# Mixture-of-experts combine stage folded into the row pipeline of the attention that follows it

## The edit

The stage `combine` and its barrier are gone. Its steps (`index`, `gather`, `turn_in`, `gate_up`, `down`, `sum`, `normE`, `scaleE`) become two more stages at the head of the row pipeline of `conv_attention`, which now has five stages and a ring of four; the normed row stays on the chip. The shared expert's transposes and products use the PSUM bank `p_t`, in which the attention turns its probabilities. Gathered rows and the input row lie in the space of the later stage's output weights, whose load moves to the end. Keys and values keep one buffer each in place of two. The splitting of `W_pack` moves into the first sixteen turns of `experts`, whose result ring `ys` goes from sixteen buffers to four. The diff is cut: the removed `combine` is as shown above, and in `conv_attention` steps without a change of work are left out.

```diff
-class SplitWeights(Weights):
+class LateWeights(Weights):
+    def start_wo(self, eng):
+        eng.dma_start(self.wo[:, :, :], self.wo_src).then_inc(self.wo_loaded, 16)
+    def wait_wo(self, eng):
+        eng.wait_ge(self.wo_loaded, 16)
+class SplitWeights(LateWeights):
...
-def experts(nc, sems, const, x_in, token_at, weights, slot_y):
+def experts(nc, sems, const, x_in, token_at, weights, ahead, slot_y):
+    YBUF = 4
...
-        order = [(5, "down", 0), (1, "turn", 0), (3, "turn_h", 0), (2, "gate_up", 0)]
+        ahead.begin_split(sems, sb)
+        order = [(5, "down", 0), (1, "turn", 0), (3, "turn_h", 0), (2, "gate_up", 0), (2, "split", 0), (1, "raw", 0)]
...
-            def step(name, k, t, buf, times):
-                if name == "turn" and t >= NBUF:
-                    sp.wait_ge(y_full.sem, y_full.at(t - NBUF, 1))
-                    weights.load(sp, t, buf)
-
-            run_turns(sp, step)
+            EARLY = 4
+            for t in range(TURNS):
+                if t < NB:
+                    ahead.split_load(sp, t, t % 2)
+                if EARLY <= t < EARLY + TURNS - NBUF:
+                    sp.wait_ge(y_full.sem, y_full.at(t - EARLY, 1))
+                    weights.load(sp, t - EARLY + NBUF, (t - EARLY) % NBUF)
...
+                if name == "split" and isinstance(t, int) and t < NB:
+                    ahead.split_act(act, t)
...
-                    if not first_use(times):
-                        dve.wait_ge(stored[buf], 16 * times)
-                    dve.tensor_copy(ys[:, buf].rearrange("p e d -> p (e d)"), p_y[two][0:CAP, :])\
+                    if not first_use(times) or buf >= YBUF:
+                        dve.wait_ge(stored[buf % YBUF], 16 * (NBUF // YBUF * times + buf // YBUF))
+                    dve.tensor_copy(ys[:, buf % YBUF].rearrange("p e d -> p (e d)"), p_y[two][0:CAP, :])\
                        .then_inc(y_ready.sem, 1)
+                if name == "split" and isinstance(t, int) and t < NB:
+                    ahead.split_dve(dve, t, t % 2, t // 2)
...
 def conv_attention(...)
         order = [
-            (3, "turn_p", 3), (2, "turn", 5), (3, "out", 1), (3, "mix", 3), (2, "turn", 6), (3, "out", 2),
-            (2, "turn", 7), (3, "out", 3), (2, "score", 0), (1, "turn_x", 0), (3, "norm", 0),
...
+            (1, "index", 0), (2, "sum", 0), (5, "turn_p", 3), (2, "turn_in", 0), (1, "gather", 0), (2, "sum", 1), (2, "sum", 2), (4, "turn", 5), (5, "out", 1), (5, "mix", 3), (2, "sum", 3), (4, "turn", 6), (2, "sum", 4), (2, "gate_up", 0), (5, "out", 2),
+            (4, "turn", 7), (2, "down", 0), (5, "out", 3), (2, "sum", 5), (4, "score", 0), (3, "turn_x", 0), (5, "norm", 0),
+            (4, "softmax", 0), (4, "score", 1), (3, "project", 0), (2, "normE", 0), (5, "scale", 0), (4, "softmax", 1),
+            (4, "normalise", 0), (3, "project", 1), (3, "project", 2), (4, "score", 2), (3, "turn", 0),
+            (4, "normalise", 1), (4, "softmax", 2), (4, "turn_p", 0), (2, "scaleE", 0), (3, "project", 3), (3, "turn", 1),
...
 TensorE:
+                if name == "turn_in":
+                    pe.wait_ge(xin_loaded[ring], 16 * (half + 1))
+                    pe.wait_ge(p_turned_out.sem, p_turned_out.at(b - 3, G))
+                    pe.wait_ge(yE_ready.sem, yE_ready.at(b - 1, 1))
+                    for t in range(KD):
+                        ins = pe.transpose(p_t[:, t * P:(t + 1) * P], xin[:, ring, t * P:(t + 1) * P],
+                                           const["ident"][:, :])
+                    ins.then_inc(xin_turned.sem, 1)
+                if name == "gate_up":
+                    pe.wait_ge(xinT_out.sem, xinT_out.at(b, 1))
+                    for m, w in enumerate((wg, wu)):
+                        for t in range(KD):
+                            ins = pe.matmul(p_t[0:F_MOE, m * P:(m + 1) * P], w[:, t, :], xinT[:, t, :],
+                                            start=(t == 0), stop=(t == KD - 1))
+                    ins.then_inc(gu_full.sem, 1)
+                if name == "down":
+                    pe.wait_ge(h_ready.sem, h_ready.at(b, 1))
+                    pe.matmul(p_t[:, 0:D], hE[:, :], wd[:, :], start=True, stop=True).then_inc(yE_full.sem, 1)
                 if name == "turn_x":
-                    pe.wait_ge(x_loaded[par], 16 * (half + 1))
+                    pe.wait_ge(x_ready.sem, x_ready.at(b, 1))
...
 ScalarE:
-            ahead.start(act)
+            weights.start(act)
+                if name == "turn_x" and isinstance(b, int) and b == 0:
+                    weights.start_wo(act)
+                if name == "turn_x" and isinstance(b, int) and b == 1:
+                    ahead.start(act)
...
 GpSimd:
+                if name == "gather":
+                    pool.wait_ge(at_ready.sem, at_ready.at(b, 1))
+                    pool.wait_ge(summed.sem, summed.at(b - 2, TOPK))
+                    apart(pool, const)
+                    for j in range(TOPK):
+                        pool.indirect_dma_start(
+                            out=rows[:, par % 2, j, :], out_offset=None, in_=slot_y,
+                            in_offset=bass.IndirectOffsetOnAxis(rows_at[:, par % 2, j:j + 1], 0))\
+                            .then_inc(gathered[par % 2], 16)
...
 VectorE:
+                if name == "sum":
+                    if k == 0:
+                        dve.wait_ge(gathered[par], 16 * TOPK * (2 * half + ring // 2 + 1))
+                        dve.wait_ge(xin_loaded[ring], 16 * (half + 1))
+                        dve.wait_ge(x_ready.sem, x_ready.at(b - 1, 1))
+                    else:
+                        dve.wait_ge(summed.sem, summed.at(b, k))
+                    dve.scalar_tensor_tensor(
+                        out=acc[:, :], in0=rows[:, par, k, :],
...
+                if name == "normE":
+                    link = Chain(dve, normE_chain, b)
+                    dve.wait_ge(yE_full.sem, yE_full.at(b, 1))
+                    dve.wait_ge(summed.sem, summed.at(b, TOPK))
...
+                    dve.tensor_tensor(acc[:, :], p_t[:, 0:D], acc[:, :], ALU.add).then_inc(yE_ready.sem, 1)
+                    dve.wait_ge(yE_ready.sem, yE_ready.at(b, 1))
+                    norm_stats(dve, link, const, acc[:, :], statsE[:, :], mvE).then_inc(varE_ready.sem, 1)
+                if name == "scaleE":
+                    dve.wait_ge(rstdE_ready.sem, rstdE_ready.at(b, 1))
...
+                    dve.tensor_scalar(xs[:, ring, :], acc[:, :], mvE[:, 0:1], mvE[:, 3:4], ALU.subtract, ALU.mult)\
+                       .then_inc(x_ready.sem, 1)
```

More of the change, by code:

```diff
@@ L1025, in experts @@
         loaded = [sems(f"D_x_loaded{n}") for n in range(NBUF)]
-        stored = [sems(f"D_stored{n}") for n in range(NBUF)]
+        stored = [sems(f"D_stored{n}") for n in range(YBUF)]
         turned, turned_out = ev("turned"), ev("turned_out")
@@ L1138, in _ @@
         def _(dve):
-            for e in (h_ready, y_ready):
+            for e in (ahead.halves, h_ready, y_ready):
                 e.credit(dve)
@@ L1356, in conv_weights, with conv_attention @@
     t.load(t.rope[:, 1].rearrange("p c d -> p (c d)"), rope_k)
-    t.load(t.wo[:, :, :], w_o.rearrange("(h d) n -> d h n", d=P))
+    t.wo_src = w_o.rearrange("(h d) n -> d h n", d=P)
     return t
-def conv_attention(nc, sems, const, x_in, weights, ahead, x_out):
+def conv_attention(nc, sems, const, x_in, slot_y, slot_of, weight_of, ws_gate, ws_up, ws_down, weights, ahead,
+                   x_out):
     NH, NKV, HD = 16, 8, P
@@ L1373, in conv_attention @@
     G = NH // 4
+    RING = 4
     with ExitStack() as ctx:
@@ L1387, in conv_attention @@
         band = sb("band", [P, 2, NKV, P])
-        xs = sb("xs", [P, 2, D])
-        xres = sb("xres", [P, 2, D])
+        wg = sb("wg", [P, KD, F_MOE])
+        wu = sb("wu", [P, KD, F_MOE])
+        wd = sb("wd", [F_MOE, D])
+        rows_at = sb("rows_at", [P, 2, TOPK], U32)
+        xinT = sb("xinT", [P, KD, P])
+        gate = sb("gate", [F_MOE, P])
+        hE = sb("hE", [F_MOE, P])
+        acc = sb("acc", [P, D])
+        statsE = sb("statsE", [P, 6])
+        mvE = sb("mvE", [P, 4])
+        xs = sb("xs", [P, RING, D])
         x_masked = sb("x_masked", [P, KD, P])
@@ L1397, in conv_attention @@
         qT = sb("qT", [P, 2, NQ, U])
-        kT = sb("kT", [P, 2, NKV, P])
-        v = sb("v", [P, 2, NKV, HD])
+        kT = sb("kT", [P, NKV, P])
+        v = sb("v", [P, NKV, HD])
+        rows = ahead.wo[:, 0:2 * TOPK, :].rearrange("p (r k) n -> p r k n", r=2)
+        xin = ahead.wo[:, 2 * TOPK:2 * TOPK + RING, :]
         nmax = sb("nmax", [P, 2, 4])
@@ L1419, in conv_attention @@
         s_band = sems("F_bands_ready")
-        x_loaded = [sems("F_x_loaded0"), sems("F_x_loaded1")]
-        res_loaded = [sems("F_residual_loaded0"), sems("F_residual_loaded1")]
+        s_ws = sems("F_shared_weights_loaded")
+        at_ready = ev("rows_at_ready")
+        xin_loaded = [sems(f"F_xin_loaded{n}") for n in range(RING)]
```

(137 more changed lines are left out.)

207 lines of the change are left out of this document (29 added, 178 removed).

## What the kernel has to compute

```python
# layer 0, feed-forward: 64 experts, 6 per token, F = 96, and one shared expert
topk_w, topk_ids = _grouped_topk(x @ gate_w, bias)
y = _routed_moe(x, topk_w, topk_ids, w_gate, w_up, w_down)       # each expert on its own tokens
shared = silu(x @ ws_gate) * (x @ ws_up) @ ws_down
x = layernorm(x + y + shared)
# layer 1, attention: 16 heads, 8 key/value heads, head size 128
qkv = x @ W_pack                                                 # 256 x 4096
q, k = rope(q), rope(k)
k, v = causal_conv2(k, conv_k), causal_conv2(v, conv_v)          # w0 * previous token + w1 * this one
probs = softmax(where(causal, q @ k.T / sqrt(128), -big))
x = layernorm(x + (probs @ v) @ W_o)
```

## The kernel as it stood

| | before |
|---|---|
| median of the timed runs | 2006.77 us (2004.9 to 2009.74) |
| profiled execution: time, span | 2011.64 us, 2009.9 us |
| mean granted TensorE clock | 0.894 |
| PE, DVE, ACT, POOL busy | 82%, 54%, 40%, 29% |

### Profiler output for the unedited kernel

The page is one execution under the profiler, slowest core; times in us unless marked ns, Lnnn a source line. Parts: engine busy times, 40 slices in busy tenths (PEclk is TensorE's granted clock), DMA queues, the critical chain, the costliest instruction groups (busy, mean ns, idle before and its releaser), DMA issues. The chain is left out here.

```text
span 2009.9 us, 34991 instructions
## 1 busy us (share of the span) xinstructions
PE 1657.6 (82%) x10198; PEld 1335.3 (66%) x10260; DVE 1089.2 (54%) x2920; ACT 803.7 (40%) x2555; POOL 577.6 (29%) x676
## 2 busy tenths in 40 slices
PE   3888888639442339999999999889999988999998
PEld 2766666425231228888888888756666667889897
DVE  3457666754273554445353535246666655666665
ACT  2677656303110104434343434345565552222222
POOL 0011000017474413424242424123333331222222
PEclk9799979559755559999999999899999998999999
DMA  3021111008588740000000000011111100000000
GB/s 108 21 60 47 54 40 38 6 12 258 179 122 114 108 113 4 14 8 16 8 16 8 16 8 13 12 52 38 40 53 38 56 16 25 16 23 16 16 23 11
DMA packets 84568, 91.71 MB, mean 46 GB/s; under 512 B 17923, under 2 KB 71459, under 8 KB 84483
## 3 DMA queue, kind: packets, MB, share of 16 engines
q1 hardware_dynamic: 64528, 64.23, 10.8%
q0 software_dynamic: 7680, 19.41, 6.7%
q10 hardware_dynamic: 12272, 7.05, 1.4%
HBM read 77.02 MB, written 13.63 MB: 45 GB/s over the span
## 5 line engine op out<-in xcount | busy, mean ns | idle before, releaser
L1605 POOL TENSOR_TENSOR F_rot<-F_r_cos,F_r_sin 128x512 f32<-128x512 f32 x96 | 122.6, 1283 | 108.9 <-DVE F_r_sin L1665 108.8
L1495 PE MATMUL F_p_proj<-F_high,F_x_high 128*128 128x512 f32 x256 | 114.6, 448 | 16.9 <-ACT F_x_high L1564 12.2
L2322 ACT ACTIVATE H_hT_high<-H_h_masked 128x512 fp32r<-128x512 f32 (+1 forms) x80 | 45.5, 569 | 202.1 <-DVE H_h_masked L2400 197.7
L2336 POOL TENSOR_TENSOR H_gated<-H_gate,H_weight 128x512 f32<-128x512 f32 x64 | 67.5, 1055 | 192.1 <-ACT H_gate L2317 185.6
L1548 PE MATMUL F_p_y<-F_wo,F_oT 128*128 128x256 f32 x512 | 121.0, 380 | 0.2 <-ACT F_oT L1591 0.2
L1585 ACT ACTIVATE F_probs<-F_p_s,F_nmax 128x128 f32<-128x128 f32 x256 | 90.5, 368 | 48.9 <-DVE F_nmax L1670 48.9
L1242 POOL DMA_INDIRECT E_rows<-slot_y,E_rows_at x96 | 95.5, 995 | 37.4 <-issue 26.5
L1495 PE MATMUL F_p_proj<-F_high,F_x_low 128*128 128x512 f32 x256 | 101.9, 398 | 0.0
L1495 PE MATMUL F_p_proj<-F_low,F_x_high 128*128 128x512 f32 x256 | 101.8, 398 | 0.0
L2016 ACT ACTIVATE G_probs<-G_p_s,G_nmax 128x128 f32<-128x128 f32 x256 | 90.4, 377 | 26.5 <-DVE G_nmax L2098 26.3
L1548 PEld LDWEIGHTS F_p_y<-F_wo,F_oT 128*128 128x128 f32 x512 | 92.5, 190 | 10.5 <-ACT F_oT L1591 0.5
(11 more groups left out here) (353 smaller groups left out, 4879.9 us busy)
## 6 DMA issues: line engine op xcount, KB each, us to landing
D_w_gu<-L_w_gate_up SPq DMA_DIRECT2D x32, 384.0 KB, 5.5
G_wo<-L_w_experts SPq DMA_DIRECT2D x16, 408.0 KB, 3.5
D_w_d<-L_w_down SPq DMA_DIRECT2D x32, 192.0 KB, 6.6
E_raw_weights<-L_w_pack SPq DMA_DIRECT2D x16, 256.0 KB, 12.4
slot_y<-D_ys POOLq DMA_DIRECT2D x32, 96.0 KB, 6.6
A_xs<-x SPq DMA_DIRECT2D x16, 128.0 KB, 2.5
B_zs<-ctx SPq DMA_DIRECT2D x16, 128.0 KB, 2.3
rows<-B_z SPq DMA_DIRECT2D x16, 128.0 KB
```

The lines of the kernel that those rows point to most:

```text
L1495: ins = pe.matmul(p_proj[k % 2][:, :], x[:, t, :], w[:, t, k * U:(k + 1) * U], start=(n == 0), stop=(n == len(halves) - 1))
L1605: pool.tensor_tensor(rot[:, k % 2, :], r_cos[:, k % 2, :], r_sin[:, k % 2, :], ALU.add)\
L2336: pool.tensor_tensor(gated[:, k % 2, :].rearrange("p (e f) -> p e f", e=4), gate[:, k % 2, :].rearrange("p (e f) -> p e f", e=4), weight[: ...
```

## Measured

New time over old: 0.9568, so faster.

The changed kernel takes 1918.72 us (median of 4 runs, 1905.9 to 1925.05) beside 2006.42 us of the kernel before (the table ahead has 2006.77, the upper of the two middle runs): ratio 0.9568, 95% interval 0.953 to 0.9605. The profiled execution took 1919.25 us with a span of 1917.5 us, 92.4 us less than the 2009.9 us of before; the mean granted clock went from 0.894 to 0.933.

A forecast was written before the change was run, and what follows sets the result against it. The old stage was taken as bound by waiting, attention by TensorE. Minus 168, plus 30, 16, 22 and 15 us sum to minus 85: 1922 us predicted, range 1882 to 1972, faster 0.95.

The forecast's parts named there:

- three limits of the old stage: Between last expert matmul and first projection: bound by gathers, splitting of weights and a serial chain, not by TensorE.
- The 218 us shrink to a refill of about 50, minus 168: Between experts and first projection: 23.17 us to the first matmul plus 27 for one row's chain remain; minus 168 us.
- The shared expert's matmuls at the upper clock, plus 30: In attention: the shared expert's matmuls, 60.28 us at the lower clock, take half at the upper; plus 30 us.
- TensorE's new transposes wait for the copy out of the shared bank, plus 16: In each attention row: transposes wait for the 685 ns copy, about 1 us with signalling; plus 16 us.
- The experts pay for the raw loads, plus 22: In experts: sixteen 256 KB raw loads through two buffers, 1.4 us more for each of the first sixteen turns; plus 22.
- In-order waits and ScalarE's issuing of weight loads, plus 15: In-order waits on DVE and POOL (six 995 ns gathers a row), and ScalarE issuing weight loads in an early row; plus 15.
- The feared slow case: Raw loads landing in 12.4 us (plus 62), attention rows losing 6 us (plus 96): about 2027 us; slower given 0.03.

## Afterwards

### Why the prediction was right

The forecast was 1922 us (1882 to 1972) against 2006.4 before; measured were 1918.7. The main cause was named and is shown: a stage limited by waiting was folded into one limited by TensorE, whose other engines had room. The prediction named three limits of the old stage at once, gathers, the splitting of weights and a serial chain; the runs sort them. With the split taken out of it the stage still took 197.5 us in place of 218.5, although DVE's largest wait in the kernel before was for the split's loads (60.4 us in all). Left to itself, it was paced by its gathers: over 148 us rows came 8.1 to 8.2 us apart while GpSimd issued six gathers at 1.3 us without a pause, and 10.3 to 11.4 us apart at the end, where DVE waited for the gathered rows, with the DMA engines 0.90 busy. TensorE worked 60 us of it at the lower clock level (granted 0.50, 1.2 GHz). Laid beside attention, whose rows come 34 us apart before and 37 to 39 us after, the same gathers and sums are nearly free: with them left out of the changed kernel attention took 612.8 us in place of 616.4. What lay between the last expert matmul and the first projection fell from 218.5 to 34.6 us. Moving the weights' split alone, with the stage left by itself, did not make the kernel faster, at 1.0087 of the time before (1.006 to 1.0113): by the profiles the stretch lost 21 us, and the experts gained 22. On its own the split's move pays nothing; the gain comes with the merge.

Step by step, with the spans of the two profiles (2009.9 and 1917.5 us):

- *The 218 us shrink to a refill of about 50, minus 168.* Minus 184: the refill is 34.6 us. The estimate took the 23 us that the old stage needed to its first matmul and 27 for a row's chain; the first matmul came 14.4 us after the experts and the chain took 20. With gathers and sums left out the refill was 26.7 us, so they make 8 us of it. Not all of the 184 us is gather time: some 12 us of it was TensorE waiting ahead of its first projection while ScalarE issued weight loads, and that wait came back in attention (below).
- *The shared expert's matmuls at the upper clock, plus 30.* Plus 34.5 of TensorE busy time, of which 28.9 went when the shared expert was left out: halving what its matmuls took at the lower clock was right. The other 5.6 are attention's own matmuls, which took 547.1 us in place of 541.5 at a mean granted clock of 0.98 against 1.00.
- *TensorE's new transposes wait for the copy out of the shared bank, plus 16.* 11.6 us are booked there, 0.8 to 1.2 us in 13 of the rows. But leaving out the shared expert, transposes included, cut TensorE's idle time by only 6.6 us: part of that wait seems to move to another step when it is taken away; where, no run shows.
- *The experts pay for the raw loads, plus 22.* Plus 24.8 in this profile, and 18 to 23 in four others with the same code. DVE waited 18 to 26 us for those loads, and TensorE behind it. Four buffers for the raw weights in place of two gained nothing that these profiles can tell apart (90.6 us, against 90.8 to 97.8), while the loads' landing doubled to 12.5 us. With the DMA engines busy all through those turns, at 274 GB/s, bandwidth is the likely limit; it was not isolated.
- *In-order waits and ScalarE's issuing of weight loads, plus 15.* Some 18 us (29.3 us more idle time of TensorE, less the 11.6), and one wait is most of it: TensorE stood 10.6 us in row 1 because ScalarE was issuing ten loads of a later stage. With those issued from SyncE that wait was gone and attention fell by 13.4 us. It is no price of the merge, though: before, ScalarE issued the same loads and one more just ahead of attention, and TensorE waited 12.2 us there, within the 218. The prediction counted these loads as given back and did not see them in what it took away. The six gathers a row on GpSimd, named in the same breath, cost almost nothing. Here the Trainium skill ("Trainium Kernel Development and Optimization", Key Constraints) says that loads issued from the queues of SyncE, ScalarE and GpSimd all run on the same 16 DMA engines, and that issuing from several of them saves only the sequencer's issue time. The trace agrees: SyncE took 17.3 us to issue the ten loads, ScalarE 13.3, so nothing became faster but ScalarE, which no longer stood still for 12.8 us ahead of its next activation.
- *Nothing was booked for the start of the latent stage.* It came 12.2 us after attention's last matmul in place of 6.3. Without the gathers it was 7.1 us, and 12.1 to 12.2 us in the three other variants of the changed kernel, which kept them; so it goes with them, by what way stays open.

The sum was minus 85; it is minus 92 in the profiles and minus 88 in the medians. That it comes so near is in part luck: 16 us more were removed and 11 us more given back, and the stages around took 3 us less.

The feared slow case was a raw load landing only after 12.4 us behind two buffers, so a turn every 6.2 us, and 6 us lost in each row of attention. In the experts stage the loads land in about 6 us (12.4 had been their landing beside the old stage's gathers); the turns that waited for them came 3.0 to 6.0 us apart, 4.0 on average, against 2.1 us for turns without a load; a row of attention lost 4.0 us (63.7 over 16), of which 2.2 are TensorE's own work.

### What to carry to other kernels

Before a gather-bound stage is made faster, see whether the next stage is bound by TensorE and has idle DMA, GpSimd and VectorE: here gathers and sums that paced 148 us cost about 4 us beside attention, 8 us of refill and 5 us at the start of the stage behind it, while freeing the old stage of its other work (the split) alone took 21 us away and cost 22 elsewhere. Price the merge as the refill, plus the TensorE work moved at the clock of the stage that receives it, plus the stalls at whatever buffer the two now share. Then look at who issues large weight loads at either end of a stage, before the merge too: here ScalarE's issuing held up TensorE by 12.2 us in the old kernel and by 10.6 us in the new one, and moving it to SyncE, which computes nothing, took the wait away. And before a small change is credited with a few microseconds, see how far the stage repeats where its code is the same: here by 7 us.

### What the runs showed of the hardware

Issuing one load of weights held ScalarE for up to 3.9 us, and not by its size: 0.38 us for the first of 768 KB, 3.47 and 3.85 us for the two of 512 KB behind it. From SyncE the same three took 0.38, 3.59 and 5.87 us. That they wait for the one ahead fits, but was not tested. A stretch made mostly of gathers of 1 KB rows had the DMA engines 0.90 busy while moving 116 GB/s; in the experts stage, with weight loads in plain rows, the DMA view shows 261 to 325 GB/s in the slices from 469 to 517 us.

Since the merge mixes the shared expert's Silu with the softmax's Exp, ScalarE reloads its function table in nearly every row before each of the two (attention, changed kernel; with the shared expert left out there is one such load):

```profile
L1480 ACT ACT_TABLE_LOAD x14 | 18.0, 1283 | 26.7 <-DVE F_nmax L1614 26.7
L1453 ACT ACT_TABLE_LOAD x13 | 16.7, 1283 | 0.2
```

The prediction had no term for these 34.7 us of ScalarE. They lie beside TensorE's work: leaving out the shared expert, and the reloads with it, cut TensorE's idle time by 6.6 us in all.
